# Banded attention: columns of v ordered by slot, products with v in four column groups, sums over the rounds

## The edit

The columns of wv and bv and the rows of wo are reordered on the host, from (round, slot, feature) to (slot, round, feature), so v has the four heads of slot h in columns 32h to 32h+31. The same mask in `vals` now keeps, in its copy r, the heads of round r. Head (r, h) is read from copy r, columns 32h to 32h+31, and is added to PSUM partitions 32h to 32h+31. Each group of 32 partitions is now summed over the four rounds of a tile instead of over the four heads of one round. The denominators are stored in the same new order.

```diff
@@ times_v (TensorE)
-                rows = slice(32 * r, 32 * r + 32)
                 blocks = 1 if first else 2
                 for a in range(blocks):
                     for h in range(SLOTS):
                         half, col = place(first, a, h)
-                        mm = pe.matmul(psum[rows, 6 + p, 0:P], vals[p][:, a, h, rows], probsT[r % 2][:, half, col, :],
-                                       start=(a == 0 and h == 0), stop=(a == blocks - 1 and h == SLOTS - 1))
+                        rows = slice(32 * h, 32 * h + 32)
+                        mm = pe.matmul(psum[rows, 6 + p, 0:P], vals[p][:, a, r, rows], probsT[r % 2][:, half, col, :],
+                                       start=(r == 0 and a == 0), stop=(r == ROWS - 1 and a == blocks - 1), skip_group_check=True)
                 mm.then_inc(used, 1)
@@ exponentials (ScalarE)
-                                   accum_out=sums[:, p, r * SLOTS + h:r * SLOTS + h + 1]).then_inc(exp_done, 1)
+                                   accum_out=sums[:, p, h * ROWS + r:h * ROWS + r + 1]).then_inc(exp_done, 1)
@@ arrays made on the host
+    by_slot = np.arange(P).reshape(ROWS, SLOTS, DH0).swapaxes(0, 1).reshape(-1)
...
-"win_wv": i["L1_attn_wv"].T, "win_wo": i["L1_attn_wo"].T,
+"win_wv": i["L1_attn_wv"].T[:, by_slot], "win_wo": i["L1_attn_wo"].T[by_slot],
...
-"win_bias_v": np.tile(i["L1_attn_bv"], (P, 1)),
+"win_bias_v": np.tile(i["L1_attn_bv"][by_slot], (P, 1)),
```

More of the change, by code:

```diff
@@ L3222, in _arrays @@
         "win_slope": (slope * np.sqrt(DH0)).astype(f),
-        "win_w_qk": np.stack([four_times(i["L1_attn_wq"].T), four_times(i["L1_attn_wk"].T)], 1), "is_low": is_low, "part_sign": 1 - 2 * is_low, "win_wv": i["L1_attn_wv"].T, "win_wo": i["L1_attn_wo"].T,
-        "win_bias_qk": np.stack([four_times(i["L1_attn_bq"][None])[0].T, four_times(i["L1_attn_bk"][None])[0].T], 1), "win_bias_v": np.tile(i["L1_attn_bv"], (P, 1)),
+        "win_w_qk": np.stack([four_times(i["L1_attn_wq"].T), four_times(i["L1_attn_wk"].T)], 1), "is_low": is_low, "part_sign": 1 - 2 * is_low, "win_wv": i["L1_attn_wv"].T[:, by_slot], "win_wo": i["L1_attn_wo"].T[by_slot],
+        "win_bias_qk": np.stack([four_times(i["L1_attn_bq"][None])[0].T, four_times(i["L1_attn_bk"][None])[0].T], 1), "win_bias_v": np.tile(i["L1_attn_bv"][by_slot], (P, 1)),
         "win_bo": column(i["L1_attn_bo"]),
```

## The program it belongs to

```python
q, k, v = (x @ w.T + b).reshape(B, S, 16, 8).transpose(0, 2, 1, 3)   # for each of q, k, v
scores = einsum('bhqd,bhkd->bhqk', q, k) / sqrt(8) - abs(col - row) * slopes[head]
scores = where((col > row) | (col <= row - 128), neg, scores)
probs = softmax(scores, axis=-1)
out = einsum('bhqk,bhkd->bhqd', probs, v).transpose(0, 2, 1, 3).reshape(B, S, 128)
return out @ wo.T + bo
```

## Baseline

| | us |
|---|---|
| time, median of 2 runs | 1463.72 (1451.25 to 1476.19) |
| time of the profiled execution | 1448.92 |
| its span on the slowest core | 1447.1 |
| TensorE busy in the span | 1224.0 (85%) |
| VectorE busy | 960.6 (66%) |
| ScalarE busy | 709.4 (49%) |
| GpSimd busy | 488.0 (34%) |

### One profiled run, no edit

One profiled execution on the slowest core, in us unless ns is written; L12 is line 12 of the kernel. 1 busy time (PEld: TensorE's weight loads), 2 busy tenths in 40 slices (PEclk: granted clock), 3 DMA queues, 4 the chain that ended last, 5 costly groups with the idle time before them and its releaser, 6 DMA issues. The chain is left out here.

```text
span 1447.1 us, 20482 instructions; the slowest of 8 cores (1430.8 to 1447.1 us)
## 1 busy us (share of the span) xinstructions
PE 1224.0 (85%) x7165; PEld 973.5 (67%) x7165; DVE 960.6 (66%) x1846; ACT 709.4 (49%) x1364; POOL 488.0 (34%) x443
## 2 busy tenths in 40 slices
PE   6887899969988999797389999689677959999866
PEld 2554688737876888575377777567555648999865
DVE  2453788777657787678454545569687865665578
ACT  3204566468756665564332323365456743433254
POOL 0111354111203442255343423136558531221153
PEclk9677999979998999798599999699689979999968
DMA  1102600020005200230200000230303010000030
GB/s 45 40 0 69 215 24 1 0 86 2 2 5 185 104 1 1 88 118 16 83 2 1 1 1 1 86 120 1 118 1 117 1 66 1 1 1 2 1 119 4
DMA packets 35334, 62.54 MB, mean 43 GB/s; under 512 B 7160, under 2 KB 17400, under 8 KB 34976
## 3 DMA queue, kind: packets, MB, share of 16 engines
q1 hardware_dynamic: 35232, 61.24, 12.9%
HBM read 60.93 MB, written 0.29 MB: 42 GB/s over the span
## 5 line engine op out<-in xcount | busy, mean ns | idle before, releaser
L1495 PE MATMUL banks<-moe_a_xn_high,moe_a_w_up_high 128*128 128x512 f32 x256 | 105.3, 411 | 8.2 <-DVE moe_a_combT L577 4.4
L1496 PE MATMUL banks<-moe_a_xn_low,moe_a_w_up_high 128*128 128x512 f32 x256 | 104.1, 407 | 0.0
L1497 PE MATMUL banks<-moe_a_xn_high,moe_a_w_up_low 128*128 128x512 f32 x256 | 103.7, 405 | 0.0
L1110 ACT ACTIVATE moe_b_silu<-banks 128x512 f32<-128x512 f32 x96 | 57.4, 598 | 78.0 <-PE banks L1497 77.6
L1110 ACT ACTIVATE moe_a_silu<-banks 128x512 f32<-128x512 f32 x96 | 57.4, 598 | 77.9 <-PE banks L1497 77.5
L1130 DVE TENSOR_TENSOR moe_a_full<-moe_a_silu,banks 128x512 f32<-128x512 f32 x96 | 65.8, 685 | 39.7 <-ACT moe_a_silu L1110 36.4
L1130 DVE TENSOR_TENSOR moe_b_full<-moe_b_silu,banks 128x512 f32<-128x512 f32 x96 | 65.8, 685 | 39.4 <-ACT moe_b_silu L1110 36.2
L1495 PE MATMUL banks<-moe_a_hidden_high,moe_a_w_down_high 128*128 128x512 f32 x160 | 69.0, 431 | 24.9 <-DVE moe_a_hidden_low L839 17.0
L1134 DVE TENSOR_TENSOR moe_a_hidden_low<-moe_a_full,moe_a_hidden_high 128x512 fp32r<-128x512 f32 x96 | 86.9, 906 | 1.3 <-ACT moe_a_hidden_high L1117 1.3
L1134 DVE TENSOR_TENSOR moe_b_hidden_low<-moe_b_full,moe_b_hidden_high 128x512 fp32r<-128x512 f32 x96 | 86.9, 906 | 1.3 <-ACT moe_b_hidden_high L1117 1.3
L1495 PE MATMUL banks<-moe_b_xn_high,moe_b_w_up_high 128*128 128x512 f32 x192 | 77.8, 405 | 7.0 <-DVE moe_b_combT L577 4.4
(11 more groups left out here) (521 smaller groups left out, 3555.5 us busy)
## 6 DMA issues: line engine op xcount, KB each, us to landing
moe_a_weight<-weights_by_expert SPq DMA_DIRECT2D x24, 512.0 KB, 9.0
moe_b_weight<-weights_by_expert SPq DMA_DIRECT2D x16, 512.0 KB, 7.9
moe_a_raw_up<-in_moe_up SPq DMA_DIRECT2D x2, 1024.0 KB, 9.9
moe_a_raw_down<-in_moe_down SPq DMA_DIRECT2D x2, 1024.0 KB, 11.3
window_slope<-in_win_slope SPq DMA_DIRECT2D x1, 2048.0 KB, 7.9
moe_b_raw_up<-in_moe_up SPq DMA_DIRECT2D x2, 1024.0 KB, 10.3
moe_b_raw_down<-in_moe_down SPq DMA_DIRECT2D x2, 1024.0 KB, 12.3
moe_a_raw_up<-in_moe_up SPq DMA_DIRECT2D x3, 512.0 KB, 6.5
```

What stands on the lines that cost most here:

```text
L1110: act.activation(silu[:, k % 2, :], up_slot(k, 0), ACT.Silu).then_inc(silu_done, 1)
L1495: pe.matmul(out, w_high, x_high, start=first, stop=False)
L1496: pe.matmul(out, w_high, x_low, start=False, stop=False)
L1497: return pe.matmul(out, w_low, x_high, start=False, stop=last)
```

## Expected

TensorE was taken to bound the loop: 99 us less 24 leaves 75, meeting ScalarE's 75.8; with hand-overs 81 us, 19 us less. From 1449 that is 1430 us; predicted 1432, range 1418 to 1453.

## On the chip

Change in run time: -1.6%.

| | before | after |
|---|---|---|
| median time, us | 1454.11 (10 runs) | 1428.92 (11 runs) |
| ratio | | 0.9841, 95% interval 0.9802 to 0.9880 |
| profiled execution: time, span, us | 1448.92, 1447.1 | 1435.96, 1434.2 |
| loop over tiles, first score to last attended tile, us | 104.7 to 105.6 on the 8 cores | 82.7 to 83.2 |

The account below looks back on a forecast made before the run.

Parts of the forecast that it names:

- TensorE sets the pace before: In the loop over tiles, TensorE was taken as the limit, busy 99.2 of 100 us; ScalarE 75.8, VectorE 64.4.
- Column groups overlap as row groups do: Products with v in different column groups run together, as four score matmuls of 386 ns do within 0.39 us.
- Only the second record of one head runs beside the first of the next: Products with v: nine steps of 121 ns replace 16, 1.1 us a round, saving 0.8 us, 24 us over 30 rounds.
- ScalarE is the floor: In the loop, ScalarE's 75.8 us of busy time limits the gain once TensorE falls to 75 us; loop estimated at 81 us.
- bound of 24 us for perfect overlap: Even four-way overlap, 44 us less on TensorE, cannot pass ScalarE's floor, so the gain stays under 24 us, 1.6%.
- The hand-over between the engines: TensorE and ScalarE hand over each round, so the loop was put at 81 us, above ScalarE's 75.8.
- A lower clock as the way to a slower kernel: TensorE, no longer full, gets the lower clock; its remaining 75 us double, about 1500 us; slower by over 2%: chance 0.03.

## Review

### Why the prediction was right, and which step of it was not

**The main cause.** The four heads of a round now fall into four groups of 32 columns of TensorE's array (column groups; before, all four shared one), and matmuls in different groups run at the same time. The products with v of a round, 16 records of the trace, went from 1.93 to 0.64 us. That took them off the path, and the loop over tiles went from 105 down to 83 us, where ScalarE is busy 49.97 of 50 us. Those 22 us are the 1.6% (ratio 0.9841), within its interval.

**TensorE sets the pace before: right.** It was busy 50.00 of 50 us inside the loop. With half of the products left out of the kernel before, in one column group as ever, the loop fell from 105 to 85 us.

**Column groups overlap as row groups do: right.** The prediction took this from the score matmuls, four of which, in four row groups, stood within 0.39 us. With the four heads kept in one group, but each given a sum of its own, the records stayed 109 ns apart and the time was that of before (ratio 1.0001, 0.9986 to 1.0016). So it is the group that counts, not the sum that is added to. The Trainium skill, "TensorEngine Tiling (Array Packing)", section "Key Properties", says that tiles work independently, and the traces agree: 1.93, 1.07 and 0.64 us for a round in one, two and four groups.

**"Only the second record of one head runs beside the first of the next": wrong.** A plain float32 matmul is two records on the same column group, and the prediction had a record that waits for its group hold up all those behind it. This step gave 1.1 us a round and 24 us of TensorE time saved. Measured were four records starting within about 20 ns of each other and a new four about every 109 ns, 0.64 us a round. Swapping the two loops of the products, so that the four records of a head follow each other in the program, changed almost nothing (0.66 us, loop 83 us): a record waiting for its own group does not hold up the others. The trace does not name the head of a record, so this is inferred from the times. The Trainium skill, "TensorE: Matmul & The Clock Gate", section "The mechanism", says that matmuls start and end strictly in program order. With 109 ns between records of one group, that would have made the swapped order about 1.5 us a round, by an estimate; the measured 0.66 us speaks against it for plain float32, which is two records a matmul.

**What the wrong step cost: next to nothing, because of the floor.** The saving on TensorE was 1.29 us a round, about 38 us over the loop, not 24. But ScalarE needs 2.45 us a round, and TensorE with 1.1 us of products would have needed about 2.4. A kernel with only two column groups has just that (1.07 us of products), and its loop took 84 us against 83. The 16 us or so that TensorE gained beyond the 22 are idle time: it waits 0.49 us in a round for ScalarE's copy. So the forecast time came out close although this term was too small by more than a third; the floor, which the prediction did count, hid the miss.

**ScalarE is the floor: right.** The prediction put 81 us for a loop of 100, 19 us less; the whole loop is 105 us before, and the measured gain is 22 us. Its bound of 24 us for perfect overlap held. Halving the products after the change left the loop at 83 to 85 us; shortening ScalarE's copy by 0.21 us a round took it to 77.5 us and the whole time, in one execution, to 1417 us. The hand-over between the engines, for which the sum allowed 5 us (81 rather than 76), was mis-sized: after the change ScalarE has no gaps inside the loop, and with two column groups, where TensorE needs about as much as was predicted, the loop was only 1.2 us longer.

**A lower clock as the way to a slower kernel: came only at the start of the loop.** The prediction feared that a TensorE with idle time would be granted half the clock for the whole loop, about 1500 us in all. From 345 to 395 us TensorE's idle time rose from 0 to 18%, and the granted clock stayed at 1.00. In the first 15 us of the loop on core 3 it was 0.50 after the change and 0.70 before, yet TensorE executed 89 records there against 84, and the loop took 83 us in spite of it. What these microseconds would be worth at the full clock no run shows. Later in the loop dips showed only where TensorE had still less to do, with half of the products left out.

### What to carry to other kernels

When small matmuls follow each other with 32 output columns, look at which output partitions neighbours write to: if all of one batch share a group of 32 and batches use different ones, exchanging the two indices costs no instruction, and the products of a batch run side by side. Before counting the gain, add up the busy time of the other engines in the same stretch: the gain ends at the next one, and a coarse estimate of the overlap is enough once it reaches that floor. After such a change the next microsecond is on the engine that is now without gaps, here ScalarE, with VectorE close behind it.

### What the runs showed of the hardware that was not expected

- Records of one column group, 128 columns of plain float32, follow each other at 109 ns at a granted clock of 1.00. With two groups pairs of records follow at that distance, with four groups fours, 7 ns apart inside a four. A round of 16 took 1.93, 1.07 and 0.64 us, a factor of 1.8 and 3.0.
- The order of the matmuls in the program mattered little: with the two matmuls of each group in a row the records inside a four were 13 ns apart in place of 7, and the round 0.66 us.
- The clock can fall inside a stretch in which TensorE is mostly busy. With half of the products left out, core 0 showed in one of its ten-microsecond stretches

```profile
355.00:365.00 10.00, 8.12 (x79) 5.55 (x72) 8.14 (x36) 9.59 (x36) 2.51 (x2) 0.83 0.00 1
```

  while its neighbours in time stood at 1.00 with TensorE busy 7.3 of 10. A mean of 0.83 is about a third of the stretch at 1.2 GHz and the rest at 2.4. In this stretch ScalarE, at 10.00 of 10 in the neighbours, was busy 9.59. That core's loop took 84.3 us, against 82.8 on the two cores that kept 1.00 from 345 us on.
